# Computing the router's logits inside the cross attention, not at the start of the experts

**Profiler page.** How to read it: one execution, slowest core, us unless ns; L and a number is a source line. 1 busy time by engine, 2 the same in 40 slices (tenths; PEclk the granted TensorE clock), 3 DMA queues, 4 the chain that set the end, 5 groups by cost and what they waited for, 6 DMA issues and landing times. The chain is left out here.

```text
span 1324.1 us, 43235 instructions; the slowest of 8 cores (1314.0 to 1324.1 us)
## 1 busy us (share of the span) xinstructions
PE 1107.6 (84%) x16917; PEld 777.7 (59%) x16917; DVE 962.4 (73%) x2489; ACT 763.2 (58%) x1823; POOL 549.2 (41%) x907
## 2 busy tenths in 40 slices
PE   3647776899988613999997799999999999999985
PEld 1525564466557201566664477777777777777764
DVE  5379978687740954688883688888888988888851
ACT  1123431466663011677782478787887878877862
POOL 2224431011111020000000788788887887877840
PEclk9978888699996856799997799999999999999995
DMA  8244000000000013423311312122123123110100
GB/s 239 67 74 74 1 2 23 4 5 4 5 4 1 0 50 83 91 88 125 105 53 40 107 35 68 45 63 85 33 64 85 30 67 84 47 52 28 34 24 10
DMA packets 51206, 69.54 MB, mean 53 GB/s; under 512 B 12656, under 2 KB 42874, under 8 KB 50060
## 3 DMA queue, kind: packets, MB, share of 16 engines
q1 hardware_dynamic: 50620, 66.35, 18.2%
q10 hardware_dynamic: 384, 0.41, 0.2%
HBM read 46.58 MB, written 4.13 MB: 38 GB/s over the span
## 5 line engine op out<-in xcount | busy, mean ns | idle before, releaser
L894 POOL TENSOR_TENSOR w_turned<-w_tc,w_tsn 128x512 f32<-128x512 f32 x120 | 152.7, 1273 | 8.4 <-DVE w_tsn L769 8.2
L1396 ACT ACTIVATE a_prT<-a_psE 128x512 f32<-128x512 f32 (+1 forms) x192 | 100.9, 578 | 65.9 <-PE a_psE L1239 61.5
L518 PE MATMUL w_psQK<-w_wqkv,w_xsT 128*128 128x512 f32 x240 | 128.7, 619 | 9.7 <-DVE w_tsn L769 9.0
L691 ACT ACTIVATE w_pr<-w_psS,w_nmax 128x64 f32<-128x64 f32 x480 | 111.7, 315 | 42.4 <-DVE w_nmax L784 41.6
L922 POOL TENSOR_TENSOR w_qk<-w_turned,w_rn 128x512 f32<-128x512 f32 x120 | 128.0, 1066 | 8.0
L1662 DVE CUSTOM_DVE_ANT_0 c_z<-c_ps,c_bt 128x1024 f32<-128x1024 f32 x80 | 97.0, 1214 | 14.5 <-PE c_ps L1569 11.6
L1636 ACT ACTIVATE c_pr<-c_z,c_nmax 128x1024 f32<-128x1024 f32 x80 | 91.2, 1141 | 25.8 <-DVE c_nmax L1662 25.6
L877 POOL MEMSET w_qkT<- 128x512 f32 x1 | 0.5, 524 | 227.4 <-POOLq L75 227.4
L766 DVE TENSOR_TENSOR w_tc<-w_psQK,w_rot 128x512 f32<-128x512 f32 x120 | 81.7, 680 | 15.2 <-ACT w_sq L659 14.7
L1580 PEld LDWEIGHTS c_ps<-ident,c_pr 128*128 128x128 f32 x640 | 71.7, 145 | 35.4 <-issue 34.1
L659 ACT ACTIVATE w_sq<-w_psQK 128x512 f32<-128x512 f32 x120 | 72.1, 601 | 34.7 <-PE w_psQK L518 33.4
(11 more groups left out here) (348 smaller groups left out, 2923.0 us busy)
## 6 DMA issues: line engine op xcount, KB each, us to landing
c_bt<-bias SPq DMA_DIRECT2D x16, 768.0 KB, 4.1
w_vs<-w_v SPq DMA_DIRECT2D x120, 96.0 KB, 2.1
w_wqkv<-Wqkv_dram SPq DMA_DIRECT2D x5, 1536.0 KB, 8.3
w_wo<-Wo_dram SPq DMA_DIRECT2D x6, 512.0 KB, 4.5
w_vs<-w_v SPq DMA_DIRECT2D x96, 32.0 KB, 1.9
V<-x_dram SPq DMA_DIRECT2D x4, 512.0 KB, 4.8
ln_w1T<-e_w1T_dram SPq DMA_DIRECT2D x1, 2048.0 KB
ln_w<-e_w_dram SPq DMA_DIRECT2D x1, 2048.0 KB
```

The source lines that it names most:

```text
L518: pe.matmul(psQK[:], xsT[:, WIN + t * P:WIN + (t + 1) * P], wqkv[:, b, u, 0:2 * GW], start=True, stop=True)\
L691: e = act.activation(pr[:, n % PR, c, keys], psS[:, c, keys], ACT.Exp, bias=nmax[:, n % 2, c, f:f + 1])
L894: pool.tensor_tensor(turned[:, n % 3], tc[:, n % 2].rearrange(flat), tsn[:, n % 2].rearrange(flat), ALU.add)\
L1396: act.activation(prT[:, j % 2, u, 0:width], psE[n % BANKS][:, 0:width], ACT.Exp).then_inc(s["probs"], 1)
```

**Starting point.**

| | before |
|---|---|
| median of 3 runs | 1332.64 us (1325.68 to 1415.91) |
| profiled execution | 1325.91 us |
| its span (slowest core) | 1324.1 us; all cores 1314.0 to 1324.1 us |
| mean granted clock of TensorE, by core | 0.902 to 0.907 |
| busy over the span | TensorE 84%, VectorE 73%, ScalarE 58%, GpSimd 41% |
| cross attention | from 77 to 218 us of the span |
| local attention | from 218 to 409 us |
| experts, up to their last sums | from 409.9 us to about 463 us |

**Reference program.**

```python
# one block of the model; x is (4, 1024, 128)
xn = layernorm(x)
x = x + banded_and_chosen_attention(xn) + ffn0(xn)     # this case: ffn0
...
# ffn0: attention over the 4 batch entries at each place, then a mixture of 8 experts
y1 = ln1(xn + mha(xn))                    # L=4 entries, 4 heads; mha = the "cross attention"
gates = softmax(y1 @ wg)                  # wg is (128, 8): the router
idx = argmax(gates)
loc = position of the row among the rows of the same expert (cumulative sum of the one-hot idx)
out = where(loc < 512, gates[idx] * (y1 @ w12[idx] + b12[idx]), 0)   # w1 @ w2 joined ahead
y2 = ln2(y1 + out)
```

**Patch.** Each set of four tiles is turned and multiplied with `wg` in `cross_attention`, three iterations behind (`LATE = 3`); sets 5, 6 and 7 follow after the loop. The turned tiles use the bank `psO` that `turn_o` uses, own tiles are kept in `own`, the others overwrite a free slot of `xT`, and logits go to SBUF. `experts` starts with the reduction over `logits`. `brest`, `bhigh` and `bmid` now lie in the memory of `meet`, and `wg` is loaded with the cross attention's weights.

```diff
@@ cross_attention, TensorE
             def turn_o(j):
...
+                if j >= LATE - 1:
+                    pe.wait_ge(s["logits_sb"], min(j - LATE + 2, TB - LATE))
...
+            def turn_normed(v):
+                pe.wait_ge(s["normed"], v + 1)
+                pe.wait_ge(s["oT"], v + 2 if v + LATE < TB else TB)
+                if v:
+                    pe.wait_ge(s["logits_sb"], v)
+                for l in range(L):
+                    mm = pe.transpose(psO[:, l * P:(l + 1) * P], places_of(Y, v)[:, l], ident[:])
+                mm.then_inc(s["vT_ps"], 1)
+
+            def route(v):
+                pe.wait_ge(s["vT"], 2 * (v + 1))
+                for l in range(L):
+                    mm = pe.matmul(psO[:, l * E:(l + 1) * E], own_T[:, v] if l == 0 else xT[:, (v + LATE + 2) % XTS, l],
+                                   wg[:], start=True, stop=True, skip_group_check=True)
+                mm.then_inc(s["logits"], 1)
...
                 count(4 * j)
                 if j + 1 < TB:
                     project(j + 1, range(0, 2))
+                if j >= LATE:
+                    turn_normed(j - LATE)
                 count(4 * j + 1)
                 if j + 1 < TB:
                     project(j + 1, range(2, L))
+                if j >= LATE:
+                    route(j - LATE)
                 count(4 * j + 2)
...
             turn_o(TB - 1)
+            turn_normed(TB - 3)
+            route(TB - 3)
             gather(0)
             output(TB - 1)
             for h in range(1, H):
                 gather(h)
+                if h == 2:
+                    turn_normed(TB - 2)
+                if h == 3:
+                    route(TB - 2)
+                if h == 9:
+                    turn_normed(TB - 1)
+                if h == 10:
+                    route(TB - 1)
@@ cross_attention, ScalarE
             def evacuate_x(j):
...
+                if j >= LATE + 2:
+                    act.wait_ge(s["logits"], j - LATE - 1)
...
+            def evacuate_normed(v):
+                act.wait_ge(s["vT_ps"], v + 1)
+                act.activation(own_T[:, v], psO[:, 0:P], ACT.Identity, bias=scale1[:, 1:2], scale=scale1[:, 0:1])\
+                    .then_inc(s["vT"], 1)
+                act.wait_ge(s["y_ps"], min(v + 2, TB))
+                act.activation(xT[:, (v + LATE + 2) % XTS, 1:L].rearrange("p l c -> p (l c)"), psO[:, P:L * P], ACT.Identity,
+                               bias=scale1[:, 1:2], scale=scale1[:, 0:1]).then_inc(s["vT"], 1)
+
+            def keep_logits(v):
+                act.wait_ge(s["logits"], v + 1)
+                act.activation(places_of(logits, v), psO[:, 0:L * E].rearrange("p (l e) -> p l e", l=L), ACT.Copy)\
+                    .then_inc(s["logits_sb"], 1)
...
             for j in range(TB):
+                if j >= LATE:
+                    evacuate_normed(j - LATE)
                 exponentials(j)
+                if j >= LATE:
+                    keep_logits(j - LATE)
...
             evacuate_o(TB - 1)
+            evacuate_normed(TB - 3)
+            keep_logits(TB - 3)
             keep_keys(0)
...
@@ experts
-            turn(0)
-            for g in range(groups):
-                if g + 1 < groups:
-                    turn(g + 1)
-                pe.wait_ge(s["yT"], g + 1)
-                for k in range(GR):
-                    t = g * GR + k
-                    mm = pe.matmul(psG[:, t * E:(t + 1) * E], tile(g, k), wg[:], start=True, stop=True,
-                                   skip_group_check=True)
-                mm.then_inc(s["logits"], 1)
...
-            G = psG[:, 0:NT * E].rearrange("p (t e) -> p t e", e=E)
-            dve.wait_ge(s["logits"], groups)
-            dve.tensor_reduce(mx[:], G, AX.X, ALU.max).then_inc(s["router"], 1)
+            dve.tensor_reduce(mx[:], logits[:], AX.X, ALU.max).then_inc(s["router"], 1)
```

More of the change, by code:

```diff
@@ L103, in __init__ @@
         self.win, self.wout, self.biases = tile("m_win", [P, 3 * D]), tile("m_wout", [P, D]), tile("m_biases", [P, 4 * D])
-        self.upto = tile("m_upto", [P, P], BF16)
+        self.upto, self.wg = tile("m_upto", [P, P], BF16), tile("m_wg", [P, E])
         self.w = w
@@ L110, in loads @@
                 (self.biases[:, 3 * D:4 * D], w["m_bout"].broadcast_to([P, D])),
-                (self.win[:], w["m_win"]), (self.wout[:], w["m_wout"]), (self.upto[:], w["upto"])]
+                (self.win[:], w["m_win"]), (self.wout[:], w["m_wout"]), (self.upto[:], w["upto"]),
+                (self.wg[:], w["e_wg"])]
 def load_and_normalize(nc, w, V, X, XN, ident, side, scale1, scale2, bias, joined, joined_b, later):
@@ L317, in __init__ @@
     def __init__(self, tile, w, joined, joined_b):
-        self.wg, self.earlier, self.first = tile("e_wg", [P, E]), tile("e_earlier", [P, NT]), tile("e_first", [P, E])
+        self.earlier, self.first = tile("e_earlier", [P, NT]), tile("e_first", [P, E])
         self.upper, self.ones = tile("e_upper", [P, P]), tile("e_ones", [P, P])
@@ L324, in loads @@
         w = self.w
-        return [(dst[:], w[name]) for dst, name in ((self.wg, "e_wg"), (self.earlier, "earlier"), (self.first, "first"),
+        return [(dst[:], w[name]) for dst, name in ((self.earlier, "earlier"), (self.first, "first"),
                                                     (self.upper, "upper"), (self.ones, "ones"))] + \
@@ L1686, with cross_attention @@
 CAP = B * N // E
-def cross_attention(nc, XN, Y, ident, w, weights, sc, qk_parts, qst, kst, kparts, vparts, ksel, vsel, later):
+def cross_attention(nc, XN, Y, ident, w, weights, sc, qk_parts, qst, kst, kparts, vparts, ksel, vsel, scale1, own_T, logits,
+                    later):
     BITS = 32
     XTS = 4
+    LATE = 3
     with ExitStack() as ctx:
         m = Memory(nc, ctx, "m_")
-        win, wout, biases, upto = weights.win, weights.wout, weights.biases, weights.upto
-        brest = m.sb("brest", [P, 4 * D])
-        bhigh, bmid = m.sb("bhigh", [P, 4 * D], BF16), m.sb("bmid", [P, 4 * D], BF16)
+        win, wout, biases, upto, wg = weights.win, weights.wout, weights.biases, weights.upto, weights.wg
         brows, ones = m.sb("brows", [P, 4 * D], BF16), m.sb("ones", [P, P], BF16)
@@ L1715, in cross_attention @@
         places, meet = m.sb("places", [P, KEEP], BF16), m.sb("meet", [P, 2, TB, KEEP], BF16)
+        brest = meet[:, 0, 0:4].rearrange("p t c -> p (t c)").bitcast(F32)
+        bhigh, bmid = (meet[:, 1, 2 * k:2 * k + 2].rearrange("p t c -> p (t c)") for k in range(2))
         psX, psQ, psO, psY = m.ps("psX", [P, 512]), m.ps("psQ", [P, L, 512]), m.ps("psO", [P, 512]), m.ps("psY", [P, 512])
@@ L1723, in cross_attention @@
             pn pv half_o o oT_ps oT y_ps y stats mv var rstd shift normed limit met counted rejected above need ranked
-            tied taken placed places chosen zeros meet key key_sb val val_sb later""".split()}
+            tied taken placed places chosen zeros meet key key_sb val val_sb vT_ps vT logits logits_sb later""".split()}
         block = ctx.enter_context(nc.Block())
@@ L1896, in keep_keys @@
                 act.activation(ksel[own(h), h // 2], psKey[h % 2][own(h), :], ACT.Copy).then_inc(s["key_sb"], 1)
-            act.activation(bhigh[:], biases[:], ACT.Copy).then_inc(s["bhigh"], 1)
+            act.activation(bhigh, biases[:], ACT.Copy).then_inc(s["bhigh"], 1)
             evacuate_x(0)
@@ L1902, in _ @@
             act.wait_ge(s["brest"], 1)
-            act.activation(bmid[:], brest[:], ACT.Copy).then_inc(s["bmid"], 1)
+            act.activation(bmid, brest, ACT.Copy).then_inc(s["bmid"], 1)
             act.activation(brows[32:33], brest[32:33], ACT.Copy).then_inc(s["brows"], 1)
@@ L1924, in _ @@
                 keep_keys(h)
+                if h == 2:
+                    evacuate_normed(TB - 2)
+                if h == 3:
+                    keep_logits(TB - 2)
                 if h == 7:
                     normalize(TB - 1)
+                if h == 9:
+                    evacuate_normed(TB - 1)
+                if h == 10:
+                    keep_logits(TB - 1)
         @block.gpsimd
@@ L1934, in _ @@
             pool.wait_ge(s["bhigh"], 1)
-            pool.tensor_tensor(brest[:], biases[:], bhigh[:], ALU.subtract).then_inc(s["brest"], 1)
+            pool.tensor_tensor(brest, biases[:], bhigh, ALU.subtract).then_inc(s["brest"], 1)
             pool.wait_ge(s["bmid"], 1)
@@ L2135, in _, with experts @@
             dve.tensor_tensor(X[:], X[:], Y[:, 0:TB], ALU.add)
-def experts(nc, V, YS, ident, scale1, scale2, router):
+def experts(nc, V, YS, ident, own, logits, scale2, router):
     GR = 4
-    groups = NT // GR
     with ExitStack() as ctx:
         m = Memory(nc, ctx, "e_")
-        w12, b12, wg, ones = router.w12, router.b12, router.wg, router.ones
+        w12, b12, ones = router.w12, router.b12, router.ones
         first, upper, earlier = router.first, router.upper, router.earlier
-        own, yT = m.sb("own", [P, TB, P]), m.sb("yT", [P, 2, GR, P])
```

(31 more changed lines are left out.)

**Predicted.** TensorE alone was taken to bound the experts' start, VectorE the cross attention's loop. Removing 20.3 us and adding 6.0 (2.5 in the loop, 3.5 after it) gave 14.3 us of gain; forecast 1317 us, range 1308 to 1327.

**After the run.** Run time went down by 1.5%.

| | before | after |
|---|---|---|
| median | 1330.61 us, 4 runs | 1308.49 us, 4 runs (1305.62 to 1311.03) |
| ratio, 95% interval | 1 | 0.9845 [0.9804, 0.9887] |
| profiled execution | 1325.91 us | 1309.21 us |
| span of the slowest core | 1324.1 us (core 7) | 1307.4 us (core 6) |
| granted clock, by core | 0.902 to 0.907 | 0.912 to 0.917 |

The ratio is a gain of 20.6 us, between 15.0 and 26.1; the two profiled executions differ by 16.7 us. The median of before holds an execution of 1415.91 us; executions longer than the others with a lower clock on one die are left out of the ratios, here and in the experiments.

A forecast was written before the change was run, and what follows sets the result against it.

The forecast's parts named there:

- The removed term: Experts' start: the reduction that began at 430.19 can begin at about 409.9, when TensorE began its first turn; 20.3 us removed.
- The loop: Cross attention's loop: added TensorE work stands in front of two of four counts; 0.5 us on five iterations, 2.5 us added.
- The gather: After the loop, where TensorE and VectorE feed each other: of 4 us for sets 5 to 7, 3.5 us visible.
- The experts' first microseconds: Experts' start, first reduction to first product with the answers: the 3.7 us stay, since answers are computed beside the choice.
- The sum: Whole kernel: 20.3 us removed less 6.0 us added gives a gain of 14.3 us, 1.1%; forecast time 1317 us.
- The other side: Cross attention's loop: TensorE becomes the bound at low clock, 25.8 us added against 20.3 removed, 1338 us; no separate chance.

**Why the prediction was right in its direction and range, and which steps missed.**

**The main cause.** The kernel is faster (ratio 0.9845, interval 0.9804 to 0.9887, 20.6 us) because VectorE no longer waits for TensorE to turn (transpose) all 32 tiles and multiply them with the router's weights at the experts' start. This work, the routing, now runs in sets of four tiles inside the cross attention, five sets in its loop and three behind it. That wait was 21.22 us of idle VectorE; it is 0.93 us after. By the median of the cores the stretch ahead of the first reduction went from 30.2 to 9.6 us. With the routing alone put back at the experts' start the kernel took 1.0016 times the time of before, [0.9991, 1.004], and the wait was 21.21 us again.

**The removed term.** The prediction took off 20.3 us, from the first turn to the first reduction. The stages show 20.6. This step held.

**The loop.** The prediction put 0.5 us on each of five iterations, 2.5 us, because the clock of TensorE averaged 0.84 there (from 77 to 182 us; in the eight iterations alone it was 0.86) and VectorE waited 0.50 us for a count. This step failed: the loop takes 79.6 us before, 79.5 after, and 79.5 with the routing left out. The 0.50 us were VectorE's only wait for a count in the loop on core 7; after the change there is one too, of 0.2 us. Two things show in the trace. First, products and transposes end before they are needed. A count is TensorE's sum of how many scores pass VectorE's test. An iteration at full clock (core 6 after the change):

```profile
151.18 0.81 PE L1811 MATMUL m_psO<-m_wg,m_xT 128*128 128x8 f32 x6
...
152.25 0.36 PE L1821 MATMUL m_psC<-m_met,m_ones 128*128 128x16 bf16 x8 [0.26 <-DVE m_met L2052]
...
153.33 0.16 DVE L2058 TENSOR_SCALAR m_rejected<-m_psC 128x16 int32<-128x16 f32 x1
```

The router's products are over by 152.0, the count then still waits 0.26 us for VectorE's test, and VectorE reads it only at 153.33. One iteration on, with slower products ahead of it, the margin is just used up, and VectorE still does not wait:

```profile
163.79 0.81 PE L1811 MATMUL m_psO<-m_wg,m_xT 128*128 128x8 f32 x6
...
164.46 0.34 PE L1821 MATMUL m_psC<-m_met,m_ones 128*128 128x16 bf16 x8
...
164.84 0.17 DVE L2058 TENSOR_SCALAR m_rejected<-m_psC 128x16 int32<-128x16 f32 x1
```

Second, the clock did not stay what it was. Over the loop, all cores, it was 0.86 before and without the routing, and 0.92 with it, so TensorE is busy only 3.4 us longer on core 7 for five sets, where 1.3 us each at full clock were forecast. Whether the loop would have grown had the clock stayed at 0.86 is not shown. The prediction held the clock of before fixed while it added work to the engine that the clock belongs to.

**The gather.** The prediction counted 3.5 us for the three sets behind the loop, where TensorE gathers the keys and values of 16 heads. On six cores they cost 1.2 us: 31.6 us before and without the routing, 32.8 after. The mechanism was right and the term mis-sized there: VectorE and TensorE do feed each other, and VectorE's waits for a head's values went from two times, 3.5 us, to four times, 4.6 us. But the set ahead of the first gather used time in which TensorE waited for VectorE's first comparison anyway: the gather began 2.0 us after it instead of 1.7. With that set moved behind the first gather the stretch took 34.1 us. On the other two cores, one of them the slowest, the sets cost 3.7 us (35.3 us in all), near the forecast 3.5 but for a reason that the prediction does not have: the granted clock of the stretch was 0.87 instead of 0.95, the small products of the first set took 1.43 us instead of 0.81, and the first gather began 3.3 us after the comparison. What made the clock low on these two is not shown.

**The experts' first microseconds.** The prediction said that the 3.7 us from VectorE's first reduction over the logits to its first product with the experts' answers stay. They became 6.6. This step failed, and the page of before did not show it as a cost: GpSimd's two operations that scale and shift V, 2.35 us each, ran while VectorE had nothing to do. With the wait gone they start at the same moment as the choice of the expert, and VectorE's two operations with both inputs in SBUF take 2.15 and 2.45 us instead of 0.42. That is 3.8 us more, of which 0.8 had been a wait for TensorE's answers before, so the stretch grew by 2.9. With GpSimd's scaling held back until the choice was made they took 0.43 and 0.42 us, and the stretch 3.8.

**The sum.** By the median of the cores two terms were 4.8 us too high together and one of 2.9 us was missing, so 14.3 us of gain were forecast where the stages add up to 16.5. That the two errors partly cancel is luck. Taken off the 1332.64 us of before, 14.3 us give 1318.3, not the forecast 1317. The time of 1308.49 us lies inside the range of 1308 to 1327, at its lower end. The timed gain, 15.0 to 26.1 us, holds the 16.5.

The mean span of all eight cores fell from 1321.4 us (ten executions) to 1302.5 (four), by 18.9 us; in the profiled execution of before it is 1319.3, less than in any of the ten (1319.8 to 1323.3), so 2 of the 2.4 us between 18.9 and 16.5 may be that execution alone. What is beyond the 16.5 stays open, since no stage shows it. The other side, TensorE as the bound of the loop and 1338 us, did not occur.

**What to carry to other kernels.**

Where one engine alone fills a stretch and all others wait, look for an earlier stage that another engine bounds, and check the deadlines there (when does the bounding engine read what stands behind the added work?) before charging a cost per iteration. Look at every core too: the median of the cores hid the 35.3 us of the slowest. When a wait disappears, list what the other engines did during it: that work now runs beside the engine that was idle and can slow it. Here that gave back 2.9 of 20.6 us, and with one wait on a semaphore more that stage was 2.8 us shorter again.

**What the runs showed of the hardware.**

- VectorE's subtraction of two SBUF operands began at 413.24, while GpSimd ran a multiplication with SBUF operands from 412.76 to 415.11, and ended at 415.39: 0.28 us after GpSimd. Its comparison ended at 417.87, again 0.28 us after GpSimd's next operation, at 417.59. With GpSimd held back they take 0.43 and 0.42 us. All eight cores show 2.15 and 2.45 to 2.46 us. The ends follow GpSimd's, as if VectorE had stood still until GpSimd was done. The reduction with one SBUF operand at 412.79 took its usual 0.42 us beside GpSimd, and the product with one operand in PSUM and the long reduction took their usual 1.22 and 1.93 us; GpSimd's own times were 2.34 to 2.40 us, against 2.35 with VectorE idle. The Trainium skill, page "SBUF — State Buffer", section "Who interferes with whom", says that a VectorE instruction with two SBUF inputs contends with a GpSimd instruction that reads SBUF, and that one with at most one SBUF input outside certain modes does not; the traces agree in all of these operations.
- TensorE's granted clock in the loop of the cross attention rose from 0.86 to 0.92 of full speed when five sets of transposes and small products were added (its busy time of 80 us went from 58.4 to 61.8 us on core 7), and fell back to 0.86 when they were left out. Four profiled executions agree in this on all eight cores: 0.92 after the change and with GpSimd's scaling held back, 0.85 to 0.87 before and with the routing put back.
- Before the change the same kind of work at the experts' start kept TensorE busy for 20.74 of 22 us (core 7) at a granted clock of 0.50, the lower of its two levels (1.2 GHz); with the routing put back it was busy for 20.27 of 21.2 us (core 1), again at 0.50.
- In one and the same execution the gather's granted clock was 0.95 on six cores and 0.87 on two, and the stretch took 32.8 us on the six and 35.3 on the two.
